# Latent attention: other places for the bursts of maxima among the twelve steps of a group

## The chip, the core and the metric

The kernel runs on one core of a Trainium2 chip. The metric is the time of one execution on the device, in microseconds. Five engines of the core work side by side, each through its own queue in order: TensorE (PE in the rows, its weight loads PEld), VectorE (DVE), ScalarE (ACT), GpSimd (POOL) and SyncE (SP), which issues the transfers. They wait for each other by semaphores.

## What is computed

Two layers of a transformer on 2 x 1024 tokens of width 128. The part that matters here is the attention of the first layer, with 16 heads whose keys and values come from a latent vector of width 32:

```python
q_blhd = jnp.einsum('bld,dhk->blhk', x_bld, Wq)
latent_bll = jnp.einsum('bld,dc->blc', x_bld, Wkv_down)
k_blhd = jnp.einsum('blc,chk->blhk', latent_bll, Wk_up)
v_blhd = jnp.einsum('blc,chk->blhk', latent_bll, Wv_up)
attn = jnp.einsum('bqhd,bkhd->bhqk', q_blhd, k_blhd) / jnp.sqrt(...)
mask = (jnp.arange(l)[None, :] <= jnp.arange(l)[:, None])[None, None]
attn = jax.nn.softmax(jnp.where(mask, attn, neg_inf), axis=-1)
y_blhd = jnp.einsum('bhqk,bkhd->bqhd', attn, v_blhd)
return jnp.einsum('bqhd,hdo->bqo', y_blhd, Wout)
```

Behind it come a small mixture of experts, a windowed attention and a second mixture of experts, in which the change touches nothing.

## The kernel before

The attention works in the latent space: four heads of one batch entry form a group, there are NG = 8 groups, and a group is worked through in SUB = 12 **steps**. A step is one block of 128 keys against up to 512 queries: steps 0 to 3 are the first half of the queries (512, 384, 256 and 128 columns), steps 4 to 11 the second half (512 columns, then 384, 256 and 128 in steps 9 to 11). `t` counts the 96 steps of all groups; "step k" below is `t % 12`.

In each step TensorE computes the transposed **scores** of four heads in two halves (`scores_t(t, 0)` and `scores_t(t, 1)`, line 713), two heads each, into two alternating PSUM banks. ScalarE turns each into exponentials (`exps`, line 1116); a bank is free for the next scores but one as soon as its exponential is done. GpSimd masks the diagonal blocks (`mask`, line 475) and adds the tiles of two steps (`add_pair`, line 488). Two steps later TensorE multiplies the exponentials with the **values** (`values`, line 729), and for every second step with ones, which gives the **sums** of the softmax (`sums`, line 746). ScalarE moves the finished values out (line 1123), takes the logarithm of the sums and its inverse (lines 1130, 1135), and VectorE and GpSimd each normalise one half of the queries (`normalise`, lines 1450 and 465; VectorE's stands in its queue behind step 1).

The exponentials need the maximum of each row of scores, and this is found ahead, for the group that comes next. The scores needed for it are cut into NB = 9 **bursts** a group (`burst(m)`, lines 680 and 684): four matmuls (or eight) that fill the four banks of `stT`, and where a diagonal block is among them four or eight short matmuls that add the mask. VectorE reduces a burst in `take(m)` (lines 1423, 1428). Burst m waits until burst m - 1 has been reduced (`max_taken`), since both use the same banks. Behind the ninth burst VectorE combines the two halves (`row_max`, line 1435); in step 8 TensorE turns the result (`turn_max`, line 689, the **turn**), ScalarE negates it, and SyncE places it beside the queries. In step 8 TensorE also projects a finished group (`project`, line 698), in all but the first two groups. Ten bursts (PRE) come before the loop, the other 62 inside it; the last group has none.

Where a burst stands is written out by hand: SLOTS names nine places of a group as (step, part), part 0 between the two halves of the scores and part 1 at the end of the step, and EXTRA adds places in the first group, where eight bursts are left to do before the first turn in the loop. `burst_table` hands the bursts to these places in order, and both TensorE's queue and VectorE's queue are laid out by it. TensorE's order within a step is this (line 772 on); in steps 1 and 5 (`first`) the values stand ahead of the first scores and the sums between the two halves, otherwise the values stand between the halves and the sums, in odd steps, at the end:

```python
if first: values(t - LAG)
scores_t(t, 0)
if first and pp is not None: sums(pp)
if not first: values(t - LAG)
if (t, 0) in BURST_AT: burst(BURST_AT[t, 0])
scores_t(t, 1)
if not first and pp is not None: sums(pp)
...
if (t, 1) in BURST_AT: burst(BURST_AT[t, 1])
```

Of the kernel before, what the change touches and what calls it, by code (L numbers as in the profile page):

```python
# [43 lines left out]
          [(4, 1), (6, 1)]]  # L44
NB = len(BURSTS)
assert sorted(u for b in BURSTS for u in b) == [(i, h) for i in range(QB) for h in range(1 + (i >= 4))]
PRE, EXTRA = NB + 1, ((1, 1), (3, 1))
SLOTS = ((8, 1), (9, 1), (11, 0), (0, 1), (2, 1), (4, 0), (5, 0), (6, 1), (7, 1))
STEPS = SUB * NG
TURN = 8  # L50
TAIL = NG - 2
# [11 lines left out]
def burst_table():  # L63

    table, m = {}, PRE
    for t in range(STEPS):
        for part in range(2):
            if ((t % SUB, part) in SLOTS or (t, part) in EXTRA) and m < NB * NG:
                table[t, part] = m
# [1719 lines left out]
```

## Time and profile before

| | us |
|---|---|
| median of 3 runs (745.29 to 749.03) | 745.3 |
| the profiled execution | 744.98 |
| its span, first to last instruction | 743.3 |

| stretch of the span, us | what runs | TensorE busy | VectorE | ScalarE | GpSimd | granted clock |
|---|---|---|---|---|---|---|
| 67 to 104 | steps of the first group | 30.73 | 22.43 | 18.37 | 15.40 | 0.65 |
| 104 to 140 | one period | 31.46 | 22.87 | 23.92 | 26.62 | 1.00 |
| 140 to 177 | one period | 34.49 | 22.75 | 23.92 | 26.07 | 0.95 |
| 177 to 213 | one period | 33.42 | 23.74 | 23.92 | 26.61 | 1.00 |
| 213 to 249 | one period | 33.34 | 23.72 | 23.92 | 26.61 | 1.00 |
| 321 to 366 | steps without bursts, and the end of the loop | 38.64 | 4.68 | 28.86 | 37.17 | 1.00 |

Busy times are in us within the stretch. TensorE's matmuls are pipelined and their ends are modelled, so a matmul that waits inside a pair counts as busy. A row of a timeline merges neighbouring instructions of one kind: start, duration of the whole, engine, line, operation, what it writes and reads, how many; in brackets the engine's idle time before it and what ended it. The granted clock is a share of TensorE's full speed, 2.4 GHz.

### The profile page before, as it was taken

The numbers are of one execution on the slowest core, as the hardware profiler recorded it, in microseconds if no ns is written. First come the engines' busy times: TensorE is split into PE (matmuls) and PEld (weight loads), VectorE is DVE, ScalarE is ACT, GpSimd is POOL, SyncE is SP. The second block draws the span as 40 slices with busy tenths as digits, with TensorE's granted clock in tenths as the row PEclk, the third lists the DMA queues.
The fourth block names the chain that finished last, engine by engine and source line by source line (L and its number), as shares of the span: only waits on it lengthen the run. The fifth ranks groups of instructions, "written<-read, shape, count | busy, mean of one in ns | idle before, by whom it ended". The sixth has DMA issues, their size and how long they took to land.

```text
span 743.3 us, 11274 instructions
## 1 busy us (share of the span) xinstructions
PE 646.6 (87%) x4210; PEld 258.6 (35%) x4210; DVE 451.3 (61%) x539; ACT 457.8 (62%) x803; POOL 354.2 (48%) x360
## 2 busy tenths in 40 slices
PE   8787889899999999998787699977989789799996
PEld 7344222222222222222244245532434333344442
DVE  2765566566675766630165668765596487568674
ACT  4652367576757675767363556665765876765773
POOL 4170367677686767687700367200342333233442
PEclk9995599999999999999988989986999999999999
DMA  8113025000000000000020000000000000000001
GB/s 198 43 43 86 1 54 118 1 2 2 1 2 1 2 1 1 2 1 1 1 114 0 0 2 0 1 0 1 0 1 0 1 1 0 1 0 1 15 14 29
DMA packets 12114, 13.84 MB, mean 19 GB/s; under 512 B 3504, under 2 KB 8224, under 8 KB 11680
## 3 DMA queue, kind: packets, MB, share of 16 engines
q1 hardware_dynamic: 12064, 13.18, 7.3%
q8 instruction: 31, 0.51, 0.3%
q14 instruction: 19, 0.16, 0.1%
HBM read 5.77 MB, written 1.05 MB: 9 GB/s over the span
## 4 chain that ended last, share of the span: by engine, by line
PE 57%; DVE 20%; ACT 11%; issue 7%; POOL 4%; POOLq 0%; ACTq 0%; DVEq 0%
PE stT L964 7%; PE bankY L729 7%; PE bank L713 7%; PE bank L988 7%; ACT probs L1116 5%; DVE part_max L1428 5%; PE bankM L746 4%; DVE hid L1720 3%; PE stT L680 3%; PE stT L857 3%; PE stT L684 2%; DVE hidh L1725 2%; POOL hidh L532 2%; DVE row_max L1435 1%; ACT hidh L1286 1%
## 5 line engine op out<-in xcount | busy, mean ns | idle before, releaser
L1428 DVE TENSOR_REDUCE part_max<-stT 128x4 f32<-128x2048 f32 (+2 forms) x80 | 147.8, 1864 | 89.5 <-PE stT L684 58.2
L532 POOL TENSOR_TENSOR hidh<-hid,hidh 128x1024 f16<-128x1024 f32 x32 | 76.1, 2378 | 185.6 <-ACT hidh L1286 185.6
L1116 ACT ACTIVATE probs<-bank 128x512 f32<-128x512 f32 (+2 forms) x256 | 112.1, 491 | 67.4 <-PE bank L713 64.5
L713 PE MATMUL bank<-q_st,lat 97*128 97x512 f16 (+3 forms) x384 | 108.0, 344 | 15.1 <-ACT probs L1116 7.7
L1720 DVE TENSOR_TENSOR hid<-bankY,hid 128x1024 f32<-128x1024 f32 x64 | 78.3, 1223 | 65.0 <-PE bankY L975 57.4
L988 PE MATMUL bank<-hidh,w2h 128*128 128x512 f16 x384 | 94.9, 383 | 19.2 <-DVE hidh L1725 10.5
L964 PE MATMUL stT<-xnh,w1h 128*128 128x512 f16 x384 | 95.1, 385 | 0.0
L1286 ACT ACTIVATE hidh<-hid 128x1024 f16<-128x1024 f32 x64 | 67.1, 1049 | 16.9 <-DVE hid L1720 16.4
L488 POOL TENSOR_TENSOR probs<-probs 128x768 f32<-128x768 f32 (+1 forms) x32 | 67.1, 2096 | 21.2 <-PE bankY L729 21.2
L1281 ACT ACTIVATE hid<-stT 128x1024 f32<-128x1024 f32 x64 | 65.1, 1016 | 18.3 <-PE stT L964 18.3
L713 PEld LDWEIGHTS bank<-q_st,lat 97*128 97x128 f16 x384 | 28.8, 98 | 120.6 <-ACT probs L1116 70.0
L488 POOL TENSOR_TENSOR hT<-hT,probs 128x1024 f32<-128x1024 f32 (+1 forms) x32 | 49.0, 1543 | 30.4 <-PE bankY L729 29.2
L729 PE MATMUL bankY<-probs,latO 128*32 128x512 f32 (+2 forms) x512 | 57.2, 520 | 4.9 <-POOL probs L475 4.9
L988 PEld LDWEIGHTS bank<-hidh,w2h 128*128 128x128 f16 x384 | 35.4, 98 | 70.1 <-DVE hidh L1725 18.7
L524 POOL TENSOR_TENSOR kx<-sq,head_of 128x512 f32<-128x512 f32 x32 | 34.0, 1086 | 48.8 <-ACT sq L1187 47.8
L964 PEld LDWEIGHTS stT<-xnh,w1h 128*128 128x128 f16 x384 | 38.2, 100 | 46.6 <-issue 3.9
L475 POOL TENSOR_SCALAR_AFFINE_SELECT probs<-probs 128x256 f32<-128x256 f32 x80 | 31.9, 415 | 33.5 <-ACT probs L1116 33.4
L488 POOL TENSOR_TENSOR rstd<-rstd,probs 128x256 f32<-128x256 f32 (+1 forms) x32 | 40.4, 1274 | 13.4 <-PE bankY L729 12.2
L1725 DVE TENSOR_TENSOR hidh<-hid,hidh 128x1024 f16<-128x1024 f32 x32 | 39.0, 1219 | 2.9 <-ACT hidh L1286 2.7
L1116 ACT ACTIVATE hT<-bank 128x512 f32<-128x512 f32 (+1 forms) x64 | 28.1, 494 | 19.2 <-PE bank L713 19.2
L1116 ACT ACTIVATE rstd<-bank 128x256 f32<-128x256 f32 (+1 forms) x64 | 28.2, 488 | 15.1 <-PE bank L713 14.5
L1423 DVE TENSOR_REDUCE part_max<-stT 128x8 f32<-128x2048 f32 x8 | 18.3, 2293 | 14.0 <-PE stT L684 14.0
(294 smaller groups left out, 947.5 us busy)
## 6 DMA issues: line engine op xcount, KB each, us to landing
q_st<-xc SPq DMA_DIRECT2D x8, 256.0 KB, 5.2
w<-in_w SPq DMA_DIRECT2D x2, 1024.0 KB, 5.8
x_rows<-in_x SPq DMA_DIRECT2D x4, 256.0 KB, 3.4
q_st<-q_hi SPq DMA_DIRECT2D x16, 64.0 KB, 2.0
q_st<-q_hi SPq DMA_DIRECT2D x8, 128.0 KB, 2.5
q_st<-sq SPq DMA_DIRECT2D x4, 256.0 KB, 5.2
out<-x_rows SPq DMA_DIRECT2D x4, 256.0 KB, 2.3
wq_wo<-in_wqT SPq DMA_DIRECT2D x1, 512.0 KB, 6.8
```

Of the source, the lines that this page charges most:

```text
L488: pool.tensor_tensor(a, a, b, ALU.add).then_inc(S["sums_ready"], 1)
L532: pool.tensor_tensor(hidh[:, u % HH, 1, :], hid[:, u % HB, :], hidh[:, u % HH, 0, :], ALU.subtract)\
L713: mm(bank[e % 2][:, 0:CH - q0], lat[0:97, bq * L + kb * P:bq * L + (kb + 1) * P], q_st[0:97, GR * g + j, c * CH + q0:(c + 1) * CH], start= ...
L729: m = mm(bankY[C0 * j:C0 * j + C0, q0:CH], latO[:, g // GR * QB + kb, :], probs_of(t)[:, j, 0:CH - q0], start=(kb == 0), stop=(kb == 4 * c ...
L964: m = mm(stT[:, u % 2, f * CH:(f + 1) * CH], w1h[:, wp, at:at + P], xnh[:, xp, cs], start=(t == 0), stop=(t == 2))
L988: m = mm(bank[q % 2][:], w2h[:, wp, at:at + P], hidh[:, u % HH, hp, f * CH:(f + 1) * CH], start=(e == 0 and n == 0), stop=(e == E1 - 1 and ...
L1116: A(probs_of(t)[:, j, 0:width], bank[e % 2][:, 0:width], ACT.Exp).then_inc(S["exp_done"], 1)
L1281: A(hid[:, u % HB, :], stT[:, u % 2, :], ACT.Silu, scale=1.0 / UP).then_inc(E["act"], 1)
L1286: A(hidh[:, u % HH, 0, :], hid[:, u % HB, :], ACT.Copy).then_inc(E["hid_hi"], 1)
L1428: last = V.tensor_reduce(part_max[:, :, u:u + 1], heads_max[:, :, at:at + width], AX.X, ALU.max)
L1720: V.tensor_tensor(h2, bankY[:].unsqueeze(1).broadcast_to([P, 2, CH]), h2, ALU.mult)\
L1725: V.tensor_tensor(hidh[:, u % HH, 1, :], hid[:, u % HB, :], hidh[:, u % HH, 0, :], ALU.subtract)\
```

## The change

Two constants that place the bursts get new values:

```diff
-PRE, EXTRA = NB + 1, ((1, 1), (3, 1))
-SLOTS = ((8, 1), (9, 1), (11, 0), (0, 1), (2, 1), (4, 0), (5, 0), (6, 1), (7, 1))
+PRE, EXTRA = NB + 1, ((3, 1),)
+SLOTS = ((8, 1), (10, 1), (0, 1), (1, 1), (2, 1), (4, 1), (5, 1), (6, 1), (7, 1))
```

Numbered from the one behind the turn (b0) to b8, the bursts of a period stand here:

| burst | b0 | b1 | b2 | b3 | b4 | b5 | b6 | b7 | b8 |
|---|---|---|---|---|---|---|---|---|---|
| before: step, place | 8 end | 9 end | 11 middle | 0 end | 2 end | 4 middle | 5 middle | 6 end | 7 end |
| after: step, place | 8 end | 10 end | 0 end | 1 end | 2 end | 4 end | 5 end | 6 end | 7 end |
| matmuls with masks | no | no | no | 8 | 4 | no | 8 | 4 | 8 |

In the first group steps 0 to 3 keep their bursts (one at each end), and only b5 and b6 move. VectorE's reductions move with their bursts; its normalisation then stands between the reductions of b3 and b4 as before. Nothing else changes: no instruction, no tile, no semaphore.

## Rows read from the trace of the kernel before

**Rows 1.** Timeline of TensorE, turns (start, us, line, op, tiles, count [idle before <-releaser])

```profile
103.85 0.28 PE L689 MATMUL stT<-identf,row_max 128*32 128x128 f32 x1 [2.02 <-DVE row_max L1435]
...
139.75 0.28 PE L689 MATMUL stT<-identf,row_max 128*32 128x128 f32 x1 [2.03 <-DVE row_max L1435]
...
177.18 0.28 PE L689 MATMUL stT<-identf,row_max 128*32 128x128 f32 x1
...
213.08 0.28 PE L689 MATMUL stT<-identf,row_max 128*32 128x128 f32 x1
```

**Rows 2.** Timeline of TensorE, steps 9 to 2 of one period

```profile
216.90 0.39 PE L680 MATMUL stT<-lat_hi,xc 32*128 32x512 f16 x4
217.23 0.39 PE L713 MATMUL bank<-q_st,lat 97*128 97x256 f16 x2
...
219.31 0.50 PE L713 MATMUL bank<-q_st,lat 97*128 97x128 f16 x2 [0.37 <-ACT hT L1116]
...
224.01 0.40 PE L680 MATMUL stT<-lat_hi,xc 32*128 32x128 f16 x8
...
224.89 0.43 PE L729 MATMUL bankY<-probs,latO 128*32 128x128 f32 x8
...
226.68 0.50 PE L713 MATMUL bank<-q_st,lat 97*128 97x384 f16 x2
227.59 0.66 PE L713 MATMUL bank<-q_st,lat 97*128 97x256 f16 x2 [0.42 <-ACT probs L1116]
...
229.51 0.40 PE L680 MATMUL stT<-lat_hi,xc 32*128 32x512 f16 x4
```

**Rows 3.** Timeline of VectorE in the same period

```profile
225.00 2.36 DVE L1428 TENSOR_REDUCE part_max<-stT 128x4 f32<-128x512 f32 x2 [1.73 <-PE stT L684]
227.27 0.68 DVE L1450 TENSOR_TENSOR y_n<-x_rows 128x512 f32<-128x512 f32 x1
...
237.35 2.29 DVE L1423 TENSOR_REDUCE part_max<-stT 128x8 f32<-128x2048 f32 x1 [1.55 <-PE stT L684]
```

**Rows 4.** Timeline of ScalarE in the same period

```profile
218.87 0.66 ACT L1116 ACTIVATE hT<-bank 128x256 f32<-128x256 f32 x2 [0.60 <-PE bank L713]
...
232.44 1.09 ACT L1116 ACTIVATE hT<-bank 128x512 f32<-128x512 f32 x2 [0.56 <-PE bank L713]
...
236.31 0.66 ACT L1123 ACTIVATE x_rows<-bankY 128x512 f32<-128x512 f32 x1
237.57 2.23 ACT L1116 ACTIVATE probs<-bank 128x512 f32<-128x512 f32 x4 [0.60 <-PE bank L713]
```

**Rows 5.** Timeline of TensorE, steps 4 to 6 of the same period

```profile
233.06 0.39 PE L680 MATMUL stT<-lat_hi,xc 32*128 32x512 f16 x4
...
234.46 0.43 PE L729 MATMUL bankY<-probs,latO 128*32 128x128 f32 x8 [0.47 <-POOL probs L475]
...
236.37 0.40 PE L680 MATMUL stT<-lat_hi,xc 32*128 32x256 f16 x8
...
237.15 0.60 PE L713 MATMUL bank<-q_st,lat 97*128 97x512 f16 x2
238.22 0.88 PE L713 MATMUL bank<-q_st,lat 97*128 97x512 f16 x2 [0.47 <-ACT probs L1116]
```

**Rows 6.** Timeline of GpSimd, behind the values of step 2

```profile
229.37 1.82 POOL L488 TENSOR_TENSOR probs<-probs 128x768 f32<-128x768 f32 x1 [0.88 <-PE bankY L729]
```

**Rows 7.** Timeline of TensorE, steps 4 and 6 of the first group

```profile
85.49 0.61 PE L680 MATMUL stT<-lat_hi,q_hi 32*128 32x512 f16 x4 [0.52 <-DVE part_max L1428]
...
93.11 0.88 PE L713 MATMUL bank<-q_st,lat 97*128 97x512 f16 x2 [0.30 <-ACT probs L1116]
```

**Rows 8.** Timelines of VectorE and GpSimd, start of the last group

```profile
321.39 2.86 DVE L1450 TENSOR_TENSOR y_n<-x_rows 128x512 f32<-128x512 f32 x1
...
321.33 2.37 POOL L488 TENSOR_TENSOR probs<-probs 128x1024 f32<-128x1024 f32 x1
```

**Rows 9.** Busy time by window: engines' us (instructions), then granted clock, DMA share, GB/s

```profile
140.00:145.00 5.00, 4.64 (x25) 0.73 (x24) 2.29 (x1) 2.01 (x5) 3.04 (x4) 0.66 0.01 2
```

## The prediction

> **What bounds the kernel now.** I read the page first: TensorE is busy for 87% of the span and no other engine for more than 62%, but that is a mean over stages, so I went to the windows of the attention loop, the only stage that the diff touches. From turn to turn of the maxima (the one transpose at the end of step 8) the loop repeats: 177.18 to 213.08 is 35.90 us, as is 103.85 to 139.75 [rows 1]. One such period holds twelve steps, nine bursts and one turn, and there are six of them. Then I read one period engine by engine in the timelines. What the reader is to see: TensorE idles where it has two step halves of scores in a row and nothing else to do, since the two score banks must first be emptied by ScalarE's exponentials: 0.37 us before step 11, 0.42 before step 2, 0.47 before step 6 [rows 2, 5]. These are the ends of steps 10, 1 and 5. Elsewhere values, sums or a burst cover the exponentials. A burst also has a partner that is not seen in TensorE's row: the next burst may not start before VectorE has reduced the last one, 2.29 to 2.36 us [rows 3]. So three chains meet: TensorE's own order, ScalarE's exponentials, and burst, reduction, burst.
>
> **The change, part by part.** No instruction is added or removed: every burst keeps its matmuls, its reduction and its number; only the places in the two queues (TensorE, VectorE) move. I call the bursts of a period b0 (right after the turn) to b8. b0, b4, b7, b8 stay. I follow one period from the turn at 213.08 and give times as they would be, on the time axis of the trace of before.
>
> b1 moves from the end of step 9, behind its sums, to the end of step 10. It cost 0.33 there (216.90 to 217.23), so all of step 10 is 0.33 early. At its new place TensorE used to wait: the pair of exponentials that started at 218.87 takes 0.66 [rows 4], now from 218.54, and the first half is through at 218.87. b1 fits in exactly that hole. Step 11 is 0.33 early, and b1 is free.
>
> b2 leaves the middle of step 11 (another 0.33, since it is a burst of b1's form) for the end of step 0, b3 leaves the end of step 0 for the end of step 1. So at the end of step 0 there stands b2, from 224.01 - 0.66 = 223.35, for 0.33 in place of b3's 0.88 (224.01 to 224.89). The values and scores behind it come at 223.68, that is 1.21 early; scores of step 1, second half, at 226.68 - 1.21 = 225.47.
>
> Here the third chain begins to bite. b3 needs b2's reduction. A reduction without masks starts about 0.45 after its burst (an estimate: VectorE's start of 237.35 lies 0.98 behind the start of b6, which has a row of masks that is about 0.5 long [rows 3, 5]) and takes 2.29: 223.80 to 226.09. TensorE would be ready at 225.90, so it waits 0.24 and starts b3 at 226.14. Step 2's scores follow 0.78 later (as from b6 to the scores behind it, 236.37 to 237.15 [rows 5]), at 226.92 instead of 227.59. Their pair took 0.66 there, with a second wait inside, where a pair of this width without a wait took 0.39 (217.23 [rows 2]). So far the change is worth 0.67 + 0.27 = 0.94 us.
>
> Then it is given back. b4 keeps its place at the end of step 2, but b3 is now one step before it and not two. b3's reduction starts 0.99 behind b3 (224.01 to 225.00) and takes 2.36: it ends at 229.49, and b4 starts at 229.54. Before, it started at 229.51 [rows 2]. TensorE is through with step 2 at 229.51 - 0.94 = 228.57, so it waits 0.97 there, and the whole gain of steps 10 to 2 is gone.
>
> What remains is made in steps 4 and 5. From 232.44 to 236.97 ScalarE has no gap (none of the rows between 232.44 and the move of the values at 236.31 has idle time before it [rows 4]): exponentials, a logarithm, exponentials, an inverse, exponentials, a move of the values. Taking b5 out of the middle of step 4 therefore gives nothing by itself: the second half of step 4's scores still waits for the pair of exponentials that ends at 233.53, its last matmul then takes about 0.3, b5 follows near 233.95 and takes 0.33, and the values of step 3 start at 234.28, against 234.46 with 0.47 of idle time for GpSimd's mask [rows 5]. Taking b6 out of the middle of step 5 does give something: scores of step 5, second half, take its old place at 236.37 (236.40, with the 0.03 lost at b4) instead of 237.15, 0.75 early. Their exponentials used to start at 237.57, 0.60 after ScalarE fell idle; now they start when the move of the values ends, at 236.97 + 0.05. That is 0.55 early. Then b6 stands where TensorE waited 0.47 before step 6; its start at 236.94 finds b5's reduction (234.40 to 236.69) done. Step 6 goes on 0.55 early at ScalarE's pace. b7 needs b6's reduction, 237.92 to 240.21, and waits 0.25; the exponentials of step 6 would hold step 7 to the same point anyway. b8, its reduction, the combined maximum and the turn follow at the old distances. **One period: -0.55 us.**
>
> Two covers have to hold. GpSimd's chain from the values of step 2 to the mask of step 3 runs from 229.37 to 234.46 now [rows 5, 6], 5.09 us; with values ending at 228.25 it ends at about 233.5, before TensorE comes (234.28). And the normalisation on VectorE, which used to stand in a quiet 0.68 at 227.27 [rows 3], now stands right behind b3's reduction at 229.49, inside GpSimd's addition (1.82 us from 228.43). The one normalisation of the trace that met such an addition took 2.86 instead of 0.68: it ended 0.55 behind the end of the addition [rows 8]. Here that gives an end near 230.9, so b4's reduction moves from 230.3 to 230.9 and ends at 233.2, still ahead of b5 at 233.95; and GpSimd loses at most 0.68, so its mask comes at 234.2. Both covers hold, by 0.7 and by 0.1 us. The Trainium skill (SBUF — State Buffer, "Who interferes with whom") says that a VectorE instruction with two SBUF inputs contends with a GpSimd instruction that reads SBUF, and that the loser blocks fully. The trace agrees (2.86 against 0.68); by that rule alone it is open who gets the port when GpSimd's addition, mask and addition follow each other without a gap, which is a rival below.
>
> The first group is apart. It runs at half clock up to step 6 (a burst like b1 takes 0.61 there instead of 0.39 [rows 2, 7]), its steps 0 to 3 are unchanged, and it loses 0.52 us before b5 and 0.30 before step 6 [rows 7], both waits of the kind that goes when b5 and b6 stand behind their step: -0.8. The last group has no bursts and stays, and so does all that follows.
>
> **Sum:** 6 x 0.55 + 0.8 = 4.1 us. The profiled execution took 744.98 (span 743.3 and 1.7 around it), which gives 740.9; the median of the runs is 745.3, 0.3 above it, so I forecast 741.2. The bounds of the unsure terms: a period between 0 (the cover of b4 or b5 fails) and -0.94 (nothing is given back at b4); the first group between 0 and -2.3 (below).
>
> **The rivals.**
> (a) The reductions take it all. If b5 starts half a microsecond later than worked out, b6, b7 and b8 each wait for the reduction before them, and the period stays at 35.90. For it: after the change b2, b3, b4 and b5, b6, b7, b8 stand at consecutive step ends, with slacks of only 0.2 to 0.7. Against it: the walk above has every one of these waits in it, and they come to 0.24, 0.97 and 0.25. Time: 745.3 - 0.8 = 744.5.
> (b) The clock helps. After 2.03 us of idle time before the turn at 139.75 TensorE's clock fell to 1.2 GHz for a while (0.66 granted from 140 to 145 [rows 9]), and that period took 177.18 - 139.75 = 37.43, 1.53 more than the next [rows 1]; after 2.02 us before the turn at 103.85 it did not, for the period behind that one took 35.90. With all times moved the fall may vanish, and the first group, without its 0.52 of idle time, may get 2.4 GHz back some microseconds sooner (1.5, an estimate from the same price). Time: 741.2 - 1.5 - 1.5 = 738.2. The same rows price the opposite, a second fall: +1.5, which lies within the range.
> (c) Slower: GpSimd keeps the port. If the normalisation cannot get in between GpSimd's addition, mask and addition, it ends when those do, 233.5 + 0.6 = 234.1; b4's reduction then ends at 236.4, b5 waits until 236.45 instead of 233.95, and scores of step 5 start at 237.14, their exponentials at 237.56 instead of 235.41: 2.15 lost and 0.55 won, +1.6 a period. It decides once the normalisation ends later than 231.6. Time: 745.3 + 6 x 1.6 - 0.8 = 754.1. Against it: in [rows 8] VectorE got in at the first boundary.
>
> **How the numbers follow.** Chances: forecast 0.50, (a) 0.25, (b) 0.18, (c) 0.07. About 0.5% (3.7 us) is what a measurement of this kernel can tell from no change; that puts the line at 741.6, 0.4 above my forecast, so of its 0.50 I count 0.32 as faster and 0.18 as within. Faster: 0.32 + 0.18 = 0.50; same: 0.18 + 0.25 = 0.43; slower 0.07. The range goes from (b) to (a) with a little more, 738.0 to 744.9; it leaves out (c) and a double fall of the clock.
>
> **What would show it.** Right: turns 35.35 apart; a wait of about 1 us of TensorE for the reduction before b4 and of 0.25 before b3 and b7; no idle time for exponentials before steps 11, 2 and 6; ScalarE without a gap between the move of the values and the exponentials of step 5; normalisations of about 1.4 us. Wrong: turns still 35.9 apart with waits before b5 or b6 (a), a normalisation beyond 2.1 us (c), or b4 that starts clearly before 229.5, counted from a turn at 213.08 (then the reduction is not what holds it, and the gain is larger).

## The result and the profile after

The changed kernel took 739.15 us (median of 7 executions, 736.47 to 741.67) against 745.3 (7 executions, 745.15 to 749.03): a ratio of 0.9899, interval 0.9877 to 0.9921. That is 1.0% less time, about twice what was forecast; the time lies inside the range, and far from the middle of it in the direction of rival (b). The profiled execution took 736.47 (span 734.7). Medians here and below are over all executions, and ratios leave out those more than 1.5% above the fastest of their kernel.

Two lines of the page of before, then three of after: the share of each engine in the chain that ended last, and TensorE's groups of the scores (line 713) and of the bursts (line 680), with busy time, mean ns | idle time before them, and what ended most of it.

```profile
PE 57%; DVE 20%; ACT 11%; issue 7%; POOL 4%; POOLq 0%; ACTq 0%; DVEq 0%
L713 PE MATMUL bank<-q_st,lat 97*128 97x512 f16 (+3 forms) x384 | 108.0, 344 | 15.1 <-ACT probs L1116 7.7
```

```profile
PE 56%; DVE 26%; ACT 8%; issue 6%; POOL 3%; POOLq 0%; ACTq 0%; DVEq 0%
L713 PE MATMUL bank<-q_st,lat 97*128 97x512 f16 (+3 forms) x384 | 104.8, 338 | 6.7 <-ACT probs L1116 2.0
L680 PE MATMUL stT<-lat_hi,q_hi 32*128 32x512 f16 (+3 forms) x192 | 15.3, 353 | 12.5 <-DVE part_max L1428 8.9
```

TensorE's idle time ahead of scores fell from 15.1 us to 6.7. VectorE's share of the chain is 26% where it was 20%: bursts wait more for reductions, as the last row says (the same group had 9.0 before, 6.5 of it for reductions).

The timeline of TensorE, turns of after:

```profile
98.77 0.28 PE L689 MATMUL stT<-identf,row_max 128*32 128x128 f32 x1 [2.03 <-DVE row_max L1435]
...
135.55 0.28 PE L689 MATMUL stT<-identf,row_max 128*32 128x128 f32 x1 [2.02 <-DVE row_max L1435]
...
170.80 0.28 PE L689 MATMUL stT<-identf,row_max 128*32 128x128 f32 x1
...
206.05 0.28 PE L689 MATMUL stT<-identf,row_max 128*32 128x128 f32 x1
```

| stretch | before | after | difference |
|---|---|---|---|
| start to first turn in the loop | 61.72 | 61.14 | -0.58 |
| first group, to the second turn | 42.13 | 37.63 | -4.50 |
| next two periods | 35.90 + 37.43 | 36.78 + 35.25 | -1.30 |
| next four periods, last turn at 320.76 and 311.81 | 143.58 | 141.01 | -2.57 |
| last turn to the end | 422.54 | 422.89 | +0.35 |

So six periods gave 3.87 us in this pair of profiles (forecast 3.3) and the first group 4.50 (forecast 0.8). The first and the last line are stretches that the change doesn't touch.

One period of after, TensorE, from the turn at 206.05; 7.03 added gives the time axis of the forecast's walk:

```profile
211.52 0.39 PE L680 MATMUL stT<-lat_hi,xc 32*128 32x512 f16 x4
...
211.95 0.50 PE L713 MATMUL bank<-q_st,lat 97*128 97x128 f16 x2
...
219.13 0.40 PE L680 MATMUL stT<-lat_hi,xc 32*128 32x128 f16 x8 [0.19 <-DVE part_max L1428]
...
222.53 0.40 PE L680 MATMUL stT<-lat_hi,xc 32*128 32x512 f16 x4 [0.91 <-DVE part_max L1428]
...
229.28 0.60 PE L713 MATMUL bank<-q_st,lat 97*128 97x512 f16 x2
229.82 0.40 PE L680 MATMUL stT<-lat_hi,xc 32*128 32x256 f16 x8
...
230.61 0.70 PE L713 MATMUL bank<-q_st,lat 97*128 97x512 f16 x2
...
233.16 0.39 PE L680 MATMUL stT<-lat_hi,xc 32*128 32x512 f16 x4 [0.31 <-DVE part_max L1423]
```

The waits ahead of steps 11 and 6 [rows 2, 5] are gone; in their place stand 0.19 before b3, 0.91 before b4 and 0.31 before b7. ScalarE, VectorE and GpSimd in the same period:

```profile
229.24 0.65 ACT L1123 ACTIVATE x_rows<-bankY 128x512 f32<-128x512 f32 x1
229.71 1.16 ACT L1116 ACTIVATE probs<-bank 128x512 f32<-128x512 f32 x2
231.09 1.09 ACT L1116 ACTIVATE probs<-bank 128x512 f32<-128x512 f32 x2 [0.22 <-PE bank L713]
...
220.12 2.36 DVE L1428 TENSOR_REDUCE part_max<-stT 128x4 f32<-128x512 f32 x2 [1.04 <-PE stT L684]
222.39 1.38 DVE L1450 TENSOR_TENSOR y_n<-x_rows 128x512 f32<-128x512 f32 x1
...
221.41 1.80 POOL L488 TENSOR_TENSOR probs<-probs 128x768 f32<-128x768 f32 x1 [1.15 <-PE bankY L729]
223.17 1.22 POOL L475 TENSOR_SCALAR_AFFINE_SELECT rstd<-rstd 128x256 f32<-128x256 f32 x2
...
226.14 0.76 POOL L475 TENSOR_SCALAR_AFFINE_SELECT probs<-probs 128x256 f32<-128x256 f32 x2
```

The exponentials of step 5 follow the move of the values without idle time, where [rows 4] had 0.60. The normalisation took 1.38 (0.68 in [rows 3], 2.86 in [rows 8]): it ended 0.56 behind the end of GpSimd's addition, as in [rows 8].

In the first group the two kernels run alike up to b4; from b4 to the turn before takes 103.85 - 81.95 = 21.90 us, after 98.77 - 81.39 = 17.38. TensorE's b4 of before and two windows of it (PE, PEld, DVE, ACT, POOL busy, then the granted clock, DMA share, GB/s), then b4, b5 and windows of after:

```profile
81.95 0.61 PE L680 MATMUL stT<-lat_hi,q_hi 32*128 32x512 f16 x4 [0.47 <-DVE part_max L1428]
```

```profile
85.00:90.00 5.00, 4.51 (x24) 0.85 (x24) 2.73 (x2) 2.66 (x5) 1.40 (x2) 0.50 0.00 0
90.00:95.00 5.00, 4.60 (x33) 1.55 (x30) 2.29 (x1) 2.17 (x4) 0.00 (x0) 0.74 0.00 0
```

```profile
81.39 0.39 PE L680 MATMUL stT<-lat_hi,q_hi 32*128 32x512 f16 x4 [0.67 <-DVE part_max L1428]
...
84.50 0.39 PE L680 MATMUL stT<-lat_hi,q_hi 32*128 32x512 f16 x4 [0.60 <-DVE part_max L1428]
```

```profile
80.00:85.00 5.00, 3.66 (x38) 1.16 (x34) 3.68 (x3) 2.62 (x6) 1.92 (x4) 0.97 0.00 0
85.00:90.00 5.00, 5.00 (x48) 1.51 (x40) 3.96 (x2) 3.64 (x7) 0.20 (x1) 1.00 0.00 0
...
100.00:105.00 5.00, 5.00 (x30) 0.77 (x28) 2.15 (x1) 2.23 (x6) 2.48 (x3) 0.66 0.73 143
```

Bursts that took 0.61 at half clock [rows 7] take 0.39 here: the clock is at 2.4 GHz from about 80 on, where it was at 1.2 GHz until beyond 90 before (granted 0.50 from 80 to 90, 0.74 from 90 to 95). Up to b4 the two kernels are the same, so that the clock is up before b4 in this execution is not the work of the change; what the change does to the clock has to come from the experiments. Behind the turn at 98.77 it falls for a while (0.66), as it did before behind the turn at 139.75 [rows 9].

### The profile page after: what moved, and what is told of

The parts are those of the page before. It is cut to its first block, busy times and chain, and to the rows that moved or that the text cites. A ratio compares the mean times of both kernels' runs of the same rounds, so it can differ in the third digit from the quotient of the medians.

```text
span 734.7 us, 11274 instructions
## 1 busy us (share of the span) xinstructions
PE 640.4 (87%) x4210; PEld 256.8 (35%) x4210; DVE 454.8 (62%) x539; ACT 457.0 (62%) x803; POOL 357.2 (49%) x360
## 4 chain that ended last, share of the span: by engine, by line
PE 56%; DVE 26%; ACT 8%; issue 6%; POOL 3%; POOLq 0%; ACTq 0%; DVEq 0%
DVE part_max L1428 9%; PE stT L964 7%; PE bank L988 7%; PE bank L713 6%; PE bankY L729 5%; PE bankM L746 4%; DVE hid L1720 4%; PE stT L680 3%; PE stT L684 3%; PE stT L857 3%; DVE part_max L1423 3%; ACT hT L1116 2%; ACT probs L1116 2%; DVE hidh L1725 2%; POOL hidh L532 2%
## 5 line engine op out<-in xcount | busy, mean ns | idle before, releaser
L713 PE MATMUL bank<-q_st,lat 97*128 97x512 f16 (+3 forms) x384 | 104.8, 338 | 6.7 <-ACT probs L1116 2.0
L680 PE MATMUL stT<-lat_hi,q_hi 32*128 32x512 f16 (+3 forms) x192 | 15.3, 353 | 12.5 <-DVE part_max L1428 8.9
```

What stands on the lines that cost most here:

```text
L713: mm(bank[e % 2][:, 0:CH - q0], lat[0:97, bq * L + kb * P:bq * L + (kb + 1) * P], q_st[0:97, GR * g + j, c * CH + q0:(c + 1) * CH], start= ...
```

## The experiments

What was to be told apart: whether the period is what the walk says, burst by burst, and where the first group's 4.5 us come from, the order of its bursts at an unchanged clock or the clock. In all of them the turn distances are read like this: first group, the next two periods, then the steady period. Times are medians, the ratio is to the kernel before on the same chip.

**Both kernels once more.** No edit.

> The kernel before, once more, to see how far its first group and its turns depend on when TensorE's clock returns. Theory A (the schedule gives 6 x 0.65 + about 0.8 us, the rest of the 6.15 us between the medians is the clock returning sooner in the first group): median 745.3, periods of 35.90 wherever the clock is full, and the clock returns at another point of the first group than at 92 in some executions, so that the distance from the first turn (61.7) to the second (103.9) is not always 42.1. Theory B (the first group itself is laid out better by the change, by 3 to 4 us at any clock): the distance stays at 42.1.

Measured: 747.32 (742.87 to 747.93), ratio 1.0009 [0.9986, 1.0031]; distances 41.50, 37.48, 37.47, 35.89.

> The changed kernel, once more. Theory A: median 738 to 740, periods of 35.25; the distance from first to second turn differs from the 37.63 of the profile shown when the clock returns later (up to 42.1 - 0.9 = 41.2), and the time of an execution follows its mean granted clock. Theory B: the distance stays at 37.6.

Measured: 739.18 (736.0 to 739.4), ratio 0.9892 [0.9858, 0.9925]; distances 38.47, 35.25, 36.85, 35.26. The gain and the period are the same as in the first pair. The profile of the unchanged kernel has a first group that the forecast didn't know: the clock rises at 80 already and falls again. TensorE, b4 and b5, then windows:

```profile
81.18 0.40 PE L680 MATMUL stT<-lat_hi,q_hi 32*128 32x512 f16 x4 [0.53 <-DVE part_max L1428]
...
84.29 0.61 PE L680 MATMUL stT<-lat_hi,q_hi 32*128 32x512 f16 x4 [1.39 <-DVE part_max L1428]
```

```profile
80.00:85.00 5.00, 3.08 (x29) 0.97 (x26) 3.46 (x3) 1.53 (x4) 1.81 (x3) 0.84 0.00 0
85.00:90.00 5.00, 5.00 (x31) 0.99 (x30) 2.25 (x1) 2.66 (x5) 0.00 (x0) 0.50 0.00 0
```

b4 took 0.40 at full clock, and then the wait before b5 is 1.39 us, not the 0.52 of [rows 7], because TensorE is sooner done with its work while VectorE's reduction takes its 2.29 us at either clock. Behind that wait the clock is at half again until about 91. So what b5's old place costs depends on the clock at which it is met.

**b6 alone** (b6 behind step 5, all else as before).

```diff
-SLOTS = ((8, 1), (9, 1), (11, 0), (0, 1), (2, 1), (4, 0), (5, 0), (6, 1), (7, 1))
+SLOTS = ((8, 1), (9, 1), (11, 0), (0, 1), (2, 1), (4, 0), (5, 1), (6, 1), (7, 1))
```

> Only b6 moves, from the middle to the end of step 5; all other bursts stand as before. My walk: the gains of b1 to b3 are given back at b4 in the changed kernel, and the whole gain of a period comes from the scores of step 5 that go ahead of b6. So the period is 35.25 to 35.35 and the time 741 to 742 (6 x 0.6 and a few tenths in the first group). Rival: the gain needs b5 at the end of step 4 as well or the earlier steps; then the period stays at 35.8 to 35.9 and the time at 745.

Measured: 743.11 (740.63 to 745.7), ratio 0.9960 [0.9936, 0.9985]; distances 40.08, 36.89, 35.32, 35.32. TensorE, one period:

```profile
215.57 0.50 PE L713 MATMUL bank<-q_st,lat 97*128 97x128 f16 x2 [0.37 <-ACT hT L1116]
...
223.86 0.66 PE L713 MATMUL bank<-q_st,lat 97*128 97x256 f16 x2 [0.42 <-ACT probs L1116]
...
236.51 0.40 PE L680 MATMUL stT<-lat_hi,xc 32*128 32x512 f16 x4 [0.31 <-DVE part_max L1423]
```

The waits ahead of steps 11 and 2 stand as before, yet 0.58 of the 0.65 us a period are there: b6's move gives them. The median is 1 to 2 us above the expected time, within the spread of executions.

**b1 to b3 alone** (b4 as ever, b5 and b6 at their old places).

```diff
-PRE, EXTRA = NB + 1, ((1, 1), (3, 1))
-SLOTS = ((8, 1), (9, 1), (11, 0), (0, 1), (2, 1), (4, 0), (5, 0), (6, 1), (7, 1))
+PRE, EXTRA = NB + 1, ((3, 1),)
+SLOTS = ((8, 1), (10, 1), (0, 1), (1, 1), (2, 1), (4, 0), (5, 0), (6, 1), (7, 1))
```

> Only b1, b2 and b3 move (to the ends of steps 10, 0 and 1); b5 and b6 stay in the middle of steps 4 and 5. My walk: 0.94 us are won up to step 2 and lost in a wait of 0.9 to 1.0 us before b4; the period stays at 35.87 to 35.95 and the time at 745 within 1 us (the first group is as before). Rival: part of the 0.94 survives to the turn, period 35.3 to 35.7, time 741 to 744.

Measured: 746.96 (744.89 to 749.11), ratio 1.0011 [0.9988, 1.0034]; distances 42.14, 35.84, 37.37, 35.84. TensorE behind the turn at 212.90:

```profile
225.97 0.40 PE L680 MATMUL stT<-lat_hi,xc 32*128 32x128 f16 x8 [0.18 <-DVE part_max L1428]
...
229.38 0.40 PE L680 MATMUL stT<-lat_hi,xc 32*128 32x512 f16 x4 [0.91 <-DVE part_max L1428]
...
237.99 0.88 PE L713 MATMUL bank<-q_st,lat 97*128 97x512 f16 x2 [0.47 <-ACT probs L1116]
```

The waits ahead of steps 11 and 2 are gone and b4 still starts 16.48 behind the turn, as before (229.51 - 213.08 = 16.43): three of the five moves give next to nothing (0.06 a period), because the 0.91 before b4 takes back what they won.

**The first group alone, and the rest alone.** The first group (t below 8) gets a list of its own.

```diff
+FIRST = ((0, 1), (1, 1), (2, 1), (3, 1), (4, 1), (5, 1), (6, 1), (7, 1))
...
-            if ((t % SUB, part) in SLOTS or (t, part) in EXTRA) and m < NB * NG:
+            if ((t, part) in FIRST if t < TURN else (t % SUB, part) in SLOTS) and m < NB * NG:
```

with the old SLOTS. Its mirror has the new SLOTS and a FIRST with (4, 0) and (5, 0).

> The new places (b5 and b6 at the ends of steps 4 and 5) in the first group alone; from its step 8 on, every burst stands as in the kernel before. Theory A (the first group gains mainly because TensorE's clock returns to full sooner): periods 35.90, first to second turn 37.5 to 41, different from execution to execution with the point at which the clock returns, time 2 to 4 us below the kernel before. Theory B (the first group gains by its order alone): 0.8 us less than 42.1, always, and 0.8 us in the time. Rival C (the first group has no part in the difference): no change, 42.1 or the spread of the kernel before.

Measured: 740.94 (740.08 to 744.55), ratio 0.9934 [0.9910, 0.9959]; distances 38.26, 35.89, 37.42, 35.90.

> The mirror: the first group as before, new places from its step 8 on. Theory A: periods 35.25; first to second turn as in the kernel before (40 to 42.1); time 3.9 us below the kernel before, give or take 1.5 for one fall of the clock more or less. Rival C: the whole difference, 6 to 7 us, is here.

Measured: 743.39 (739.85 to 745.74), ratio 0.9948 [0.9922, 0.9975]; distances 41.21, 36.76, 36.84, 35.25.

The rest alone is 0.52% or 3.9 us (interval 1.9 to 5.8), which is six times 0.65. The first group alone, two bursts moved by half a step once, is 0.66% or 4.9 us (interval 3.1 to 6.7). Together 8.8, against 7.5 to 8 for the whole change. One window of the first kernel:

```profile
85.00:90.00 5.00, 5.00 (x47) 1.56 (x48) 3.84 (x2) 4.30 (x9) 0.46 (x2) 1.00 0.00 0
```

From 85 to 90 TensorE worked through 47 matmuls at full clock, where the kernel before worked through 24 at half.

**b5 of the first group alone** (FIRST with (4, 1) and (5, 0)).

> In the first group b5 alone moves to the end of step 4; b6 and all later groups stay as before. Theory A (the scores that now go ahead of b5 fill its idle time): nearly all that the new places of the first group gave (38.3 from first to second turn, 5 to 6 us in the time): 38.3 to 39.5, periods 35.90, 3 to 5 us below the kernel before. Rival (it takes b6 too, or b6 does it): 41 or more, less than 1.5 us gained.

Measured: 743.97 (740.69 to 747.15), ratio 0.9950 [0.9931, 0.9968]; distances 39.76, 35.89, 37.43, 35.91. The single move of b5 by half a step is worth 3.3 to 3.7 us (interval of the ratio 2.4 to 5.2); full clock from about 86.

**Work in the place of the wait.** To bring the clock back without a change of order, three matmuls of 512 columns whose result isn't used stand ahead of b5 in step 4 of the first group.

```diff
+                if t == 4:
+                    pe.wait_ge(S["gates_moved"], 1)
+                    for i in range(3):
+                        mm(bankM[:], lat_hi[:, 0:P], lat_hi[:, 0:CH], start=True, stop=True)
                 if (t, 0) in BURST_AT:
```

> The kernel before with three added matmuls of 512 columns just ahead of b5 in the first group alone (their results are not used), where TensorE stood idle for 0.52 us at half clock and for 1.39 in an execution in which the clock had come back early. Theory A (that idle time keeps the clock down, or throws it down again): although work is added, which costs up to 0.8 us at half clock, the clock is full by 85 to 88 and stays so up to the turn, first to second turn takes 38 to 40 instead of 41.2 to 42.1, and the time falls 2 to 4 us below the kernel before. Rival (the clock's return has nothing to do with that idle time): first to second turn 42 to 43, time 0 to 1 us above the kernel before.

Measured: 746.40 (742.99 to 748.85), ratio 0.9990 [0.9965, 1.0015]; distances 40.17, 37.41, 37.43, 35.89. The clock came back as expected (0.92 from 85 to 90, no idle time before b5) and the first group of the profile is 2 us shorter, but the ratio gives 0.7 us (from 2.6 won to 1.1 lost): the expected gain was not found. This profile has two falls of the clock behind turns, as the second profile of the kernel before has, where the first has one. So an earlier return of the clock is shown here, and a price for it in the whole time is not. In one stretch it is: from b5 to the turn this kernel has no work added and the order of before.

```profile
86.06 0.40 PE L680 MATMUL stT<-lat_hi,q_hi 32*128 32x512 f16 x4
...
101.87 0.28 PE L689 MATMUL stT<-identf,row_max 128*32 128x128 f32 x1 [2.03 <-DVE row_max L1439]
```

It takes 101.87 - 86.06 = 15.81 us at full clock, and took 103.85 - 85.49 = 18.36 in the kernel before, at half clock until beyond 92.

**Full clock for both from the start.** 24 such matmuls ahead of the loop, in each kernel.

```diff
+            for i in range(24):
+                mm(bank[i % 2][:], lat_hi[:, 0:P], lat_hi[:, 0:CH], start=True, stop=True)
             for t in range(STEPS + SUM_LAG):
```

> The kernel before with 24 added matmuls of 512 columns on TensorE just ahead of the loop (their results are not used), so that the loop's first group runs at full clock. The added matmuls cost 5 to 10 us of their own. Theory A: the clock is full from the first step on, and the first group from its first scores to the turn takes about the same in this kernel and in the changed one with the same addition, within 0.8 us. Theory B: it is 3 us or more longer here.

Measured: 754.22 (752.18 to 759.29), ratio 1.0118 [1.0055, 1.0181]; first group 48.64.

> The changed kernel with the same 24 matmuls ahead of the loop. Theory A: first group within 0.8 us of the kernel before with that addition, periods 35.25, and the times of the two differ by 6 x 0.65 + 0.3 to 0.8 = 4.2 to 4.7 us, when as many falls of the clock lie in the one as in the other. Theory B: they differ by 7 us or more.

Measured: 747.68 (745.47 to 748.87), ratio 1.0017 [0.9995, 1.0038]; first group 46.79. The clock rose during the additions, at about 70, and fell again in both, from 77 to 98 in the one and from 83 to 90 in the other. The 6.5 us between the medians (four executions of the one, ten of the other) therefore still hold the clock; inconclusive.

The second attempt adds more ahead of the bursts of steps 1 to 4 (3, 8, 5 and 3 matmuls; the last entry is (4, 1) in the new order, where b5 stands):

```diff
+FILL = {(1, 1): 3, (2, 1): 8, (3, 1): 5, (4, 0): 3}
...
+                    for i in range(FILL[t, 0]):
+                        mm((bankY if t < 2 else bankM)[:], lat_hi[:, 0:P], lat_hi[:, 0:CH], start=True, stop=True)
```

> The kernel before with added matmuls (results not used) wherever TensorE idles early in the loop's first group: 24 ahead of the loop, then 3, 8, 5 and 3 of them just ahead of the bursts of steps 1 to 4. They take 5 to 12 us of their own. Theory A (the first group's gain beyond 0.8 us is the clock): with them the clock is full from step 1 or 2 to the end of the first group; its first-to-second turn distance is then within 1 us of the changed kernel's with the same additions. Theory B (it is the order): 3 us or more longer than there.

Measured: 755.36 (746.99 to 759.11), ratio 1.0066 [1.0032, 1.0100].

> The changed kernel with the same added matmuls at the same bursts. Theory A: clock full in the first group, first-to-second turn within 1 us of the kernel before with the additions, and the times of the two 3.9 + 0.5 to 0.9, so 4.4 to 4.8 us apart, instead of the 8.0 without them. Theory B: 7 to 9 us apart.

Measured: 746.56 (743.16 to 752.46), ratio 0.9997 [0.9965, 1.0029]. By the medians the two are 8.8 us apart, by the ratios 5.2, and their first groups take 51.10 and 47.52, which are the 3 us or more of theory B. But 2.05 of these 3.6 lie ahead of b4, where both have the same order and the same additions (32.18 and 30.13 from the first turn to b4): TensorE idled for 4.76 us before b3 in both, and the clock fell behind that, for longer in the one than in the other. So the whole times and the whole first groups are again not at one clock and decide nothing. From b4 on, however, both run at full clock (0.97 to 1.00 in every window of 5 us up to the turn), and there they can be compared. TensorE of the old order (lines here are one higher), then of the new:

```profile
95.72 0.40 PE L681 MATMUL stT<-lat_hi,q_hi 32*128 32x512 f16 x4
...
98.83 0.39 PE L681 MATMUL stT<-lat_hi,q_hi 32*128 32x512 f16 x4 [0.63 <-DVE part_max L1441]
...
114.64 0.28 PE L690 MATMUL stT<-identf,row_max 128*32 128x128 f32 x1 [2.03 <-DVE row_max L1448]
```

```profile
91.35 0.39 PE L681 MATMUL stT<-lat_hi,q_hi 32*128 32x512 f16 x4
...
108.74 0.28 PE L690 MATMUL stT<-identf,row_max 128*32 128x128 f32 x1 [2.02 <-DVE row_max L1448]
```

The old order takes 114.64 - 95.72 = 18.92 from b4 to the turn, the new one 108.74 - 91.35 = 17.39. So at full clock the order is worth 1.5 us; the new order takes the same 17.38 without additions. The old order without additions took 21.90: 3.0 us more than at full clock. (The profile of the old order is of an execution of 759.06 us, but from b5 to the turn it takes 114.64 - 98.83 = 15.81, just as the kernel with work in the place of the wait does in an execution of 743.11.)

**b4 one step later**, since the wait before it is what remains.

```diff
-PRE, EXTRA = NB + 1, ((3, 1),)
-SLOTS = ((8, 1), (10, 1), (0, 1), (1, 1), (2, 1), (4, 1), (5, 1), (6, 1), (7, 1))
+PRE, EXTRA = NB + 1, ((2, 1),)
+SLOTS = ((8, 1), (10, 1), (0, 1), (1, 1), (3, 1), (4, 1), (5, 1), (6, 1), (7, 1))
```

> The changed kernel with b4 at the end of step 3, behind the sums, instead of step 2, where TensorE waits 0.9 us for the reduction of b3. If that wait is what gives back the gain of b1 to b3, the wait goes; but then TensorE waits for exponentials before step 3 (about 0.4) and for b4's reduction before b5 (about 0.6), as three bursts follow each other again. Expected: period 35.0 to 35.2, time 0 to 1.5 us below the changed kernel. Rival (the wait at b4 is covered by ScalarE and free): period 35.25 to 35.5.

Measured: 740.10 (736.43 to 741.77), ratio 0.9893 [0.9854, 0.9932]; distances 38.15, 38.15, 35.33, 35.33. The expected 35.0 to 35.2 was missed: nothing is won over after's 35.25. TensorE:

```profile
226.33 0.50 PE L713 MATMUL bank<-q_st,lat 97*128 97x128 f16 x2 [0.37 <-ACT rstd L1116]
...
231.45 0.40 PE L680 MATMUL stT<-lat_hi,xc 32*128 32x512 f16 x4 [0.54 <-DVE part_max L1428]
```

The wait of 0.91 went to two places: to step 3's scores, where the exponentials are now uncovered, and to b5, which is one step behind b4 now.

**The masked burst earlier.** The burst with eight masks has the longest way through VectorE. It changes places in the list of after, from b3 to b1, where a long stretch without bursts follows.

```diff
-BURSTS = [[(4, 0)], [(5, 0)], [(6, 0)], [(0, 0), (2, 0)], [(3, 0)], [(7, 0)], [(1, 0), (5, 1)], [(7, 1)],
+BURSTS = [[(4, 0)], [(0, 0), (2, 0)], [(5, 0)], [(6, 0)], [(3, 0)], [(7, 0)], [(1, 0), (5, 1)], [(7, 1)],
```

> The changed kernel with another order of the bursts: the one of two blocks with eight mask matmuls and two reductions comes as b1 (end of step 10), and the two without masks as b2 and b3 (ends of steps 0 and 1). Burst and reduction of b3 then take 2.75 instead of 3.4 us from start to end, so the wait before b4 shrinks from 0.91 to about 0.7 and b4 starts 0.4 to 0.5 earlier, while the masks cost little at the end of step 10, where TensorE waits for exponentials. Expected: period 34.75 to 34.95, time 2 to 3 us below the changed kernel. Rival (the step ahead of b4 is not what holds the period): 35.2 or more.

Measured: 736.45 (733.28 to 737.99), ratio 0.9845 [0.9809, 0.9881]; distances 38.80, 36.16, 36.36, 34.77. TensorE behind the turn at 208.61:

```profile
221.81 0.39 PE L680 MATMUL stT<-lat_hi,xc 32*128 32x512 f16 x4 [0.19 <-DVE part_max L1428]
...
224.60 0.39 PE L680 MATMUL stT<-lat_hi,xc 32*128 32x512 f16 x4 [0.58 <-DVE part_max L1428]
```

From b3 to b4 it is now 2.79 us instead of 3.40 (222.53 - 219.13), and b4 starts 15.99 behind the turn instead of 16.48. This goes through to the turn whole: 0.48 a period. Its median is the lowest of all kernels here, below both.

With the additions of the second attempt put in as well:

> The kernel with the other order of bursts (masked double burst as b1), with the added matmuls as well, to see whether a clock that is full in the first group pays for them. Periods 34.8; time below the 736.45 of the same order without them if the half clock of the first group costs more than the additions (733 to 735), above it otherwise (738 to 742, if the additions cost as much as before).

Measured: 745.86 (742.89 to 747.85), ratio 0.9981 [0.9962, 1.0001]: the additions cost more than the clock gave back, which was at half again from 90 to 95 here too (0.50).

## Why the forecast was wrong

**The period: right, step by step, and slightly too small.** The forecast was 35.35, measured 35.25. Its waits were 0.24, 0.97 and 0.25; measured 0.19, 0.91 and 0.31. b4 was to start at 229.54 on the axis of before and started at 222.53 + 7.03 = 229.56. That b1 to b3 give next to nothing and b6 gives nearly all is shown by the two partial kernels (35.84 and 35.32). The 0.1 that is missing lies in step 3. The walk kept the old distance from b4 to b5, and that held a short wait: the first pair of scores of step 3 took 0.38 before, where a pair of this width takes 0.28, since its second matmul came up against the exponentials of step 2, which ended at 229.51 + 0.66 = 230.17. Now they end earlier and the 0.10 is gone (before, then after):

```profile
230.07 0.38 PE L713 MATMUL bank<-q_st,lat 97*128 97x128 f16 x2
```

```profile
223.09 0.28 PE L713 MATMUL bank<-q_st,lat 97*128 97x128 f16 x2
```

So b6 starts at 236.85 on the axis of before instead of 236.94, and b7, which waits for its reduction, and the turn come as much earlier. The kernel with b1 to b3 alone has the same 0.1: its b4 is 0.05 later than before and its turn 0.06 earlier. ScalarE was ahead of the walk as well: the exponentials of step 5 start at 236.74, not at 237.02, because I let them start when the row of the move ended (0.66 long in [rows 4]), and on ScalarE one row starts before the last one's duration is over, here 0.47 behind the start of a move of 0.65. But this does not reach the turn. ScalarE then waits 0.22 for the scores of step 6, and b6 alone, where ScalarE waits the same 0.22, gives 0.58: the walk's 0.55 and the 0.03 that it lost at b4. The sum goes from six times 0.55 to six times 0.65: 3.3 to 3.9, and the kernel with the rest alone agrees.

**The first group: the step that failed.** "Both waits of the kind that goes", -0.8, is 4.9 us by the kernel with the first group alone and 4.5 by the pair of profiles. That pair is a favourable one: the old first group takes 41.21 to 42.14 in four profiles (the two of the kernel before, b1 to b3 alone, the rest alone), 41.75 on average, and the new one 37.63 to 38.47 in four (the two of after, the first group alone, b4 later), 38.13 on average, which is 3.6 less. Two things were wrong with the term. First, I took the waits at the size that [rows 7] show, at half clock. At full clock TensorE finishes sooner and the same wait is 1.39. There b5 starts 3.11 behind b4 in either order, but in the new one the second half of step 4's scores is done by then, and from b5 to the turn it takes 14.27 (98.77 - 84.50) instead of 15.81: the order alone gives 1.5, shown by the pair at full clock from b4 on. Second, I left the rest of the stretch at half clock. In the five profiles with b5 at its old place and no work added (the two of the kernel before, b6 alone, b1 to b3 alone, the rest alone) the full clock is there to stay, up to the turn, at 90 to 93 only; in the six with b5 behind step 4 (two of after, the first group alone, b5 alone, b4 later, the masked burst earlier) at 80 to 88. The price of it in the first pair is 3.0 us, from the 21.90 and 18.92 above; by the averages of the four and four profiles it is 3.6 - 1.5 = 2.1. A reading from whole executions is weaker: (1 - mean granted clock) x 2 x span is the time spent at half clock, 91.3 us on average in 98 executions of the kernel before and 84.9 in those with the new first group alone. Such time gives back at most half of itself at full clock, here 3.2 us. But the other kernels with b5 behind step 4 have averages from 81.8 to 90.3, since falls anywhere in the span count.

That the clock's part is the clock and nothing else is not shown in the whole time by a kernel that changes the clock alone: the one that put work in the place of the wait brought the clock back and won 0.7 us, and those that were to hold it full throughout didn't. What is shown is the split of one stretch: 1.5 at full clock, and the rest only where the clock is at half. Why the clock comes back sooner with b5 behind step 4 stays open. It does so in one profile of each kernel, and in that of after it was up before b4, ahead of anything that the change moved; that part of the pair's 4.5 is luck. So is it that the time lies in the range: with the first group at -0.8 it would have been near the middle, and only the low end that (b) gave the range took in the rest.

**Rival (b)** had this mechanism, at 1.5 us and a chance of 0.18; its price was taken from a short fall behind a turn [rows 9], while the stretch at half clock here, from b4 to beyond 90, is longer and has a wait of its own in it. Its other half, the fall behind the turn vanishing, didn't come: every profile whose distances stand above, of either order, has at least one longer period among the first ones, by 1.5 us in most (37.43 against 35.90, 36.78 against 35.25), only at another turn.

**Rival (a)**, the reductions eating everything, holds for b1 to b3 and not for b5 and b6, as the walk said. **Rival (c)**, GpSimd keeping the port, fell: the normalisation got in at the first boundary and ended at 222.39 + 1.38 + 7.03 = 230.80 on the axis of before (worked out: 230.9), ahead of the 231.6 from which (c) decides. GpSimd's pair of masks behind that boundary took 1.22, where the next pair took 0.76. The Trainium skill (SBUF — State Buffer, "Who interferes with whom") has it that the order of issue decides who blocks; these rows agree, with 1.38 on the one side and 1.22 on the other.

**The base** mattered too. 745.3 was the median of three; over the 98 executions beside the experiments the same kernel has 747.25 (742.81 to 749.64). From that base the fall is 8 us (7.5 to 8 by the ratios), and 3.9 + 3.6 to 4.5 account for it.

## What to carry to other kernels

A hole in one engine is worth filling only if the partner chain fits there too: here burst, reduction, burst (2.8 us from burst to burst without masks, 3.4 with eight) took back nearly all that three of five moves had won, and putting the cheap bursts next to each other (the masked one elsewhere) gained another 0.48 us a period. A wait that is read while TensorE is at half clock must be priced at full clock as well, because the other engine doesn't slow with it: VectorE's reduction took 2.29 us at either clock, and 0.52 became 1.39. And ahead of a stretch at half clock ask what an idle time does to the clock's return, with a bound as large as half the whole stretch, not the price of one short fall elsewhere.

## What was not expected of the hardware

- The unchanged kernel's executions lie between 742.81 and 749.64 us, and the first group of two profiles takes 41.50 and 42.13. TensorE's clock first rises at 80 in the one and beyond 90 in the other, after the same work.
- A clock that had risen (0.84 granted from 80 to 85) fell again behind 1.39 us of idle time, to 0.50 from 85 to 90, while TensorE was busy for all of those 5 us.
- Work added to keep the clock up cost more than the clock gave back: 24 matmuls ahead of the loop gave a ratio of 1.0118 for the old order, and the clock fell again later.
